# A two-layer graph network on one core: contiguous transposed one-hot, accumulators cleared on ScalarE, a third early gather, finer waits

**Profile.** How to read it: one execution, slowest core, us unless ns; L and a number is a source line. 1 busy time by engine, 2 the same in 40 slices (tenths; PEclk the granted TensorE clock), 3 DMA queues, 4 the chain that set the end, 5 groups by cost and what they waited for, 6 DMA issues and landing times.

```text
span 2362.9 us, 38679 instructions
## 1 busy us (share of the span) xinstructions
PE 1595.6 (68%) x10412; PEld 1417.3 (60%) x10412; DVE 1550.6 (66%) x5926; ACT 119.4 (5%) x320; POOL 1780.2 (75%) x1672
## 2 busy tenths in 40 slices
PE   4777877776787778674666666666666666666664
PEld 3666666665566667563565656565655656665654
DVE  6566575666656665645577776777677767777776
ACT  2000000000000000000000000000000000000000
POOL 7777777777777777773777787778777777777773
PEclk9777698778877877876787777777777777777786
DMA  4334343434444333423444444444444444444441
GB/s 120 118 117 125 107 132 109 125 116 123 118 118 122 118 115 115 125 87 90 119 130 125 121 120 128 124 126 124 126 126 122 125 124 125 121 124 125 122 123 49
DMA packets 190044, 279.26 MB, mean 118 GB/s; under 512 B 78062, under 2 KB 123269, under 8 KB 190006
## 3 DMA queue, kind: packets, MB, share of 16 engines
q0 software_dynamic: 66560, 163.68, 24.4%
q1 hardware_dynamic: 103752, 100.66, 14.5%
q10 hardware_dynamic: 19693, 14.48, 2.3%
HBM read 263.98 MB, written 14.69 MB: 118 GB/s over the span
## 4 chain that ended last, share of the span: by engine, by line
POOL 53%; issue 19%; PE 16%; DMA 8%; DVE 1%; POOLq 0%; ACT 0%; DVEq 0%
POOL ring L204 27%; POOL ring L798 26%; PE ps L891 6%; DMA ring<-table,src_slot 5%; PE ps_agg L688 4%; PE ps L893 3%; DMA ring<-in_x_dram,src_slot 3%; PE ps_agg L904 1%; PE ps L467 0%; PE ps L469 0%; DVE S L856 0%; POOLq L314 0%; PE ps L468 0%; DMA q_parts<-q_blk 0%; DVE stats L322 0%
## 5 line engine op out<-in xcount | busy, mean ns | idle before, releaser
L798 POOL DMA_INDIRECT ring<-table,src_slot x832 | 979.0, 1177 | 286.8 <-issue 251.2
L204 POOL DMA_INDIRECT ring<-in_x_dram,src_slot x832 | 800.3, 962 | 259.3 <-issue 253.2
L891 PE MATMUL ps<-ring,ident 128*128 128x128 f32 x1664 | 524.7, 410 | 419.5 <-DMA ring<-table,src_slot 419.5
L688 PE MATMUL ps_agg<-S,ring 128*128 128x128 f32 x3328 | 526.6, 328 | 241.0 <-DMA ring<-in_x_dram,src_slot 234.3
L688 PEld LDWEIGHTS ps_agg<-S,ring 128*128 128x128 f32 x3328 | 495.5, 238 | 279.0 <-DMA ring<-in_x_dram,src_slot 253.4
L891 PEld LDWEIGHTS ps<-ring,ident 128*128 128x128 f32 x1664 | 378.6, 280 | 437.2 <-issue 394.0
L893 PE MATMUL ps<-q_win,ST 128*128 128x128 bf16 x2496 | 370.0, 274 | 0.0
L569 DVE SCALAR_TENSOR_TENSOR act_out<-ps,bcast 128x128 f32<-128x128 f32 x832 | 198.9, 298 | 229.1 <-PE ps L893 228.6
L893 PEld LDWEIGHTS ps<-q_win,ST 128*128 128x128 bf16 x2496 | 288.2, 130 | 35.3
L827 DVE TENSOR_SCALAR ST<-rel_bc,iota_p 128x1024 bf16<-128x1024 bf16 x104 | 260.6, 2509 | 0.1
L856 DVE TENSOR_SCALAR S<-iota_w,rel,weight 128x128 f32<-128x128 f32 x832 | 224.0, 357 | 5.6 <-ACT weight L575 3.8
(11 more groups left out here) (112 smaller groups left out, 1038.7 us busy)
## 6 DMA issues: line engine op xcount, KB each, us to landing
ring<-in_edge_attr_dram SPq DMA_DIRECT2D x103, 512.0 KB, 3.4
rel_bc<-rel_rows SPq DMA_DIRECT2D x104, 256.0 KB, 3.4
ring<-in_x_dram,src_slot POOLq DMA_INDIRECT x832
ring<-table,src_slot POOLq DMA_INDIRECT x832
q_win<-q_parts SPq DMA_DIRECT2D x104, 96.0 KB, 2.1
table<-tab_blk ACTq DMA_DIRECT2D x26, 242.0 KB
q_parts<-q_blk ACTq DMA_DIRECT2D x26, 181.5 KB
src_slot<-in_src_dram SPq DMA_DIRECT2D x206, 4.0 KB, 1.5
```

Of the source, the lines that this page charges most:

```text
L204: nc.gpsimd.indirect_dma_start(out=ring[:, u, j * D:(j + 1) * D], out_offset=None, in_=x, in_offset=bass.IndirectOffsetOnAxis(ap=src_slot[ ...
L688: last = nc.tensor.matmul(ps_agg[u % 2][:, at:at + W], ring[:, u, lhs_at + j * D:lhs_at + (j + 1) * D], S[:, u, j, :], start=j == 0, stop= ...
L798: nc.gpsimd.indirect_dma_start(out=ring[:, u, 2 * j * D:2 * (j + 1) * D], out_offset=None, in_=table, in_offset=bass.IndirectOffsetOnAxis( ...
L891: nc.tensor.matmul(cols, ident[:, :], ring[:, u, (2 * j + 1) * D:(2 * j + 2) * D], start=True, stop=False)
```

**Starting point.**

| what | value |
|---|---|
| time, median of 3 runs | 2357.73 us (2357.71 to 2360.64) |
| span of the profiled execution | 2362.9 us |
| busy: PE, PEld, DVE | 68%, 60%, 66% |
| busy: ACT, GpSimd (POOL) | 5%, 75% |
| layer 0, 60 to 600 us: PE, DVE, POOL busy | 395.8, 327.2, 409.2 us of 540 |
| layer 1, 1300 to 1800 us: PE, DVE, POOL busy | 325.7, 361.8, 397.6 us of 500 |
| granted TensorE clock in these two | 0.80 and 0.79 of full |
| first and last gather of layer 1 begin | 1094.8 and 2326.1 us |

**Reference program.**

```python
# layer 0
msg = concat([x[src], edge_attr]) @ W_msg.T + b_msg
h = segment_sum(msg, dst) / max(deg, 1)
x = layernorm(x + relu(concat([x, h]) @ W_app.T + b_app))
# layer 1
h = relu(concat([x[src], x[dst]]) @ W1 + b1)
w = sigmoid(h @ W2 + b2)[:, 0]
agg = segment_sum(w[:, None] * x[src], dst)
x = layernorm(x + layernorm(x + agg) * gamma + beta)
```

**Change tried.**

`rel_nat` is stored tile by tile, so that the relative destinations of a broadcast row stand in the order in which `ST` holds them; VectorE then writes `ST` contiguously where before it wrote one element in every 128. A small `zero` tile replaces the clearing of `acc_x` on VectorE in the prologue, and ScalarE clears the three accumulators from it; before layer 1 ScalarE clears `acc_x` pair by pair, where VectorE cleared it whole. GpSimd gathers three groups instead of two in the prologue. In layer 0 TensorE does the edge half of a group one step ahead; the products go to a PSUM bank of their own and wait for each cut by itself; the two stores of a pair have semaphores of their own, and GpSimd waits for `table` alone. At the ends of both layers a few phases change places. The cut diff:

```diff
@@ -38,7 +38,7 @@
 REST_P, REST_J = REST // TILES, REST % TILES
 SLOTS = 4
 TURNS = G // SLOTS
-EARLY = 2
+EARLY = 3
 PEELED = 3
 W = 128
 PAIRS = TURNS
...
@@ -228,7 +230,6 @@
                     sp.dma_start(ring[:, u, GE:2 * GE], edge_g[u]).then_inc(edge_in[u], DMA)
                 sp.wait_ge(dve_pro, 4)
                 sp.dma_start(rel_rows, rel_nat[:, :]).then_inc(rel_out, DMA)
-                sp.wait_ge(rel_out, DMA)
             @block.gpsimd
             def _(pool):
...
@@ -244,10 +245,10 @@
             @block.vector
             def _(dve):
+                nc.vector.memset(zero[:, :], 0.0).then_inc(zero_ok, 1)
                 nc.vector.memset(dst_nat[:, :], N - 1).then_inc(memset_ok, 1)
                 nc.vector.memset(ones[:, :], 1.0).then_inc(memset_ok, 1)
                 nc.vector.memset(no_node[:, :], NO_NODE)
-                nc.vector.memset(acc_x[:, :], 0.0).then_inc(acc_zero, 1)
                 dve.wait_ge(iota_ok, 2)
                 nc.vector.tensor_copy(iota_w[:, :], iota_i[:, :])
                 nc.vector.tensor_copy(iota_p[:, :], iota_pi[:, :])
...
@@ -263,7 +264,9 @@
                 dve.wait_ge(dve_pro, 2)
                 nc.vector.tensor_scalar(base[:, :], low[:, :], float(BASE_MAX), None, ALU.min).then_inc(dve_pro, 1)
                 dve.wait_ge(dve_pro, 3)
-                nc.vector.tensor_scalar(rel_nat[:, :], dst_f[:, :], base[:, 0:1], None, ALU.subtract).then_inc(dve_pro, 1)
+                nc.vector.tensor_scalar(rel_nat[:, :].rearrange("g (j p) -> g p j", j=TILES),
+                                        dst_f[:, :].rearrange("g (p j) -> g p j", j=TILES),
+                                        base[:, 0:1], None, ALU.subtract).then_inc(dve_pro, 1)
                 nc.vector.tensor_scalar(base_l[:, :], ones[0:G, :], base[:, 0:1], None, ALU.mult)
                 nc.vector.tensor_tensor(spread[:, :], high[:, :], base[:, :], ALU.subtract)
                 nc.vector.tensor_tensor(fits[:, 1:2], low[:, :], floor[:, :], ALU.is_ge).then_inc(dve_pro, 1)
...
@@ -293,9 +296,10 @@
             @block.scalar
             def _(act):
-                act.wait_ge(acc_zero, 1)
-                nc.scalar.copy(acc_e[:, :], acc_x[:, :])
-                nc.scalar.copy(acc_deg[:, :], acc_x[0:1, :])
+                act.wait_ge(zero_ok, 1)
+                for acc, n in ((acc_x, D), (acc_e, D), (acc_deg, 1)):
+                    nc.scalar.copy(acc[0:n, :].rearrange("p (k w) -> p k w", w=W),
+                                   zero[0:n, :].unsqueeze(1).to_broadcast([n, WINDOWS, W]))
                 act.wait_ge(pe_pro, 1)
                 nc.scalar.copy(wT[:, :, :].rearrange("p a b -> p (a b)"), ps4[0][:, :])
                 nc.scalar.copy(bcast[:, 0:3, :].rearrange("p a b -> p (a b)"), ps4[1][:, 0:3 * D])
...
@@ -373,8 +377,7 @@
             if there(t - 1):
                 act.wait_ge(mix, t)
             for to, of, n in ((n_x, acc_x, D), (n_e, acc_e, D), (n_deg, acc_deg, 1)):
-                last = nc.scalar.copy(to[0:n, :], of[0:n, bass.ds(PN * t, PN)])
-            last.then_inc(cut, 1)
+                nc.scalar.copy(to[0:n, :], of[0:n, bass.ds(PN * t, PN)]).then_inc(cut, 1)
         def pe_x0(pe, t, final=False):
...
@@ -396,17 +399,19 @@
         def pe_products0(pe, t):
-            pe.wait_ge(cut, t + 1)
-            if there(t - 1):
-                pe.wait_ge(parts, t)
-            hs = ps4[0][:, 0:PN]
+            pe.wait_ge(cut, 3 * t + 1)
+            if there(t - 1):
+                pe.wait_ge(prod_cp, t)
+            hs = ps_hs[:, 0:PN]
             nc.tensor.matmul(hs, waT, n_x[:, :], start=True, stop=False)
+            pe.wait_ge(cut, 3 * t + 2)
             nc.tensor.matmul(hs, wbT, n_e[:, :], start=False, stop=False)
+            pe.wait_ge(cut, 3 * t + 3)
             nc.tensor.matmul(hs, b_msg_row, n_deg[:, :], start=False, stop=True).then_inc(prod, 1)
         def act_products0(act, t):
             act.wait_ge(prod, t + 1)
-            nc.scalar.copy(turned[:, 0:PN], ps4[0][:, 0:PN]).then_inc(prod_cp, 1)
+            nc.scalar.copy(turned[:, 0:PN], ps_hs[:, 0:PN]).then_inc(prod_cp, 1)
         def pe_mix0(pe, t):
...
@@ -464,9 +469,14 @@
                 pe.wait_ge(p_cp, t)
             for v in range(2):
                 x1_v, cols = x1T[:, BN * v:BN * (v + 1)], slice(v * D, (v + 1) * D)
-                nc.tensor.matmul(ps4[0][0:BN, cols], x1_v, w1_sb[:, D:2 * D], start=True, stop=True)
                 nc.tensor.matmul(ps4[3][0:BN, cols], x1_v, w1_sb[:, 0:D], start=True, stop=False)
                 last = nc.tensor.matmul(ps4[3][0:BN, cols], ones[0:1, 0:BN], b1_row, start=False, stop=True)
+            last.then_inc(pq_p, 1)
+            if there(t - 1):
+                pe.wait_ge(parts, t)
+            for v in range(2):
+                x1_v, cols = x1T[:, BN * v:BN * (v + 1)], slice(v * D, (v + 1) * D)
+                last = nc.tensor.matmul(ps4[0][0:BN, cols], x1_v, w1_sb[:, D:2 * D], start=True, stop=True)
             last.then_inc(pq, 1)
         def dve_parts0(dve, t):
...
@@ -485,14 +495,14 @@
             nc.vector.tensor_tensor(lo, q_rest[:, :, :], mid, ALU.subtract).then_inc(parts, 1)
         def act_store0(act, t):
-            act.wait_ge(pq, t + 1)
-            if there(t - 1):
-                act.wait_ge(tab_out, 2 * DMA * t)
+            act.wait_ge(pq_p, t + 1)
+            if there(t - 1):
+                act.wait_ge(tab_out, DMA * t)
             nc.scalar.copy(tab_blk[:, :, D:2 * D], ps4[3][0:BN, 0:2 * D].rearrange("p (v d) -> p v d", v=2)).then_inc(p_cp, 1)
             act.wait_ge(p_cp, t + 1)
             act.dma_start(pair_rows(table, t), tab_blk[:, :, :]).then_inc(tab_out, DMA)
             act.wait_ge(parts, t + 1)
-            act.dma_start(pair_rows(q_parts, t), q_blk[:, :, :]).then_inc(tab_out, DMA)
+            act.dma_start(pair_rows(q_parts, t), q_blk[:, :, :]).then_inc(q_out, DMA)
 
         def sp_x1_pair(sp, t):
...
@@ -558,7 +568,10 @@
             return nc.vector.tensor_tensor(into[:, bass.ds(at, W)], into[:, bass.ds(at, W)], psum_cols, ALU.add)
         def tables_stored(eng):
-            eng.wait_ge(tab_out, PAIRS * 2 * DMA)
+            eng.wait_ge(tab_out, PAIRS * DMA)
+
+        def parts_stored(eng):
+            eng.wait_ge(q_out, PAIRS * DMA)
         def dve_logits(dve, u, g, first_bank):
...
@@ -677,8 +690,8 @@
                         step(i, u)
                 for u in range(SLOTS):
                     step(TURNS - 1, u)
+                dve_parts0(dve, PAIRS - 2)
                 sums(TURNS - 1, SLOTS - 1)
-                dve_parts0(dve, PAIRS - 2)
                 for phase in (dve_sum0, dve_norm0, dve_parts0):
                     phase(dve, PAIRS - 1)
...
@@ -690,13 +703,9 @@
                                                 start=j == 0, stop=j == TILES - 1)
                     return last
-                def step(i, u):
+                def edges(i, u):
+
                     g = SLOTS * i + u
-                    if u == 0 and there(i - 2):
-                        pe_pq0(pe, i - 2)
-                    if u == 2 and there(i - 1):
-                        pe_x0(pe, i - 1)
-                        pe_products0(pe, i - 1)
                     pe.wait_ge(edge_in[u], DMA * (i + 1 + is_last(i, u)))
                     pe.wait_ge(s_ready, g + 1)
                     if there(g - 2):
...
@@ -704,13 +713,27 @@
                     summed(u, W, GE)
                     pe.wait_ge(sum_ready, g + 1)
                     nc.tensor.matmul(ps_agg[u % 2][0:1, 2 * W:3 * W], ones[:, 0:1], S_sum[:, u, :], start=True, stop=True)
+
+                def step(i, u):
+                    if u == 0 and there(i - 2):
+                        pe_pq0(pe, i - 2)
+                    if u == 2 and there(i - 1):
+                        pe_x0(pe, i - 1)
+                        pe_products0(pe, i - 1)
+                    if not is_last(i, u):
+                        edges(*ahead(i, u))
                     if u == 2 and there(i - 1):
                         pe_mix0(pe, i - 1)
+                    if is_last(i, u):
+                        pe_turn0(pe, PAIRS - 2)
+                        pe_x0(pe, PAIRS - 1, final=True)
+                        pe_pq0(pe, PAIRS - 2)
                     pe.wait_ge(gath0[u], TILES * DMA * (i + 1))
                     summed(u, 0, 0).then_inc(agg0, 1)
-                    if u == 3 and there(i - 1):
+                    if u == 3 and there(i - 1) and not is_last(i, u):
                         pe_turn0(pe, i - 1)
+                edges(0, 0)
                 for n in range(PEELED * SLOTS):
                     step(*divmod(n, SLOTS))
                 with pe.Fori(PEELED, TURNS - 1) as i:
...
@@ -718,12 +741,16 @@
                         step(i, u)
                 for u in range(SLOTS):
                     step(TURNS - 1, u)
-                pe_pq0(pe, PAIRS - 2)
-                pe_x0(pe, PAIRS - 1, final=True)
                 for phase in (pe_products0, pe_mix0, pe_turn0, pe_pq0):
```

(41 more changed lines are left out.)

**After the run.** Change in run time: -6.6%.

The changed kernel takes 2200.68 us, median of 4 runs (2199.15 to 2202.74), against 2358.57 us for the kernel before: a ratio of 0.9336, 95% interval [0.9323, 0.9349], so 157.9 us less. It lies inside the forecast range, 16.7 us above the forecast 2184 us.

The account below looks back on a forecast made before the run. GpSimd's issue of indirect gathers was taken to bound both layers. Gains of 164 + 3.5 + 3 + 1 + 2 = 173.5 us, taken from 2357.7 us, gave 2184 us, range 2160 to 2215 us.

Parts of the forecast that it names:

- The main cause: Layer 1: VectorE's 2.50 us one-hot blocks one gather in each of 104 groups; written contiguously it takes 0.3 to 0.75 us.
- Layer 1's term: Layer 1's gathers: excess over layer 0's mean is 179 us; some 15 us stay, about 164 us come back.
- TensorE's busy share: Layer 1: rises from 65% to some 75% as the period falls from 11.8 to 10.2 us, still behind GpSimd.
- the boundary between the layers: Last gathered sums to the products, 5.3 us: taking out the matmuls between gives about 3.5 us; finer waits 3 us more.
- the finer waits: Start of layer 1: its gathers no longer wait for the store of the parts, 2.85 us; gives 3 us.
- The tail's shorter chain: End of layer 0: matmuls taken out from between last sums and products, about 3.5 us, and finer waits, 3 us.
- The small terms: Third early gather at most 1 us, the end's reordering 2 us; the cleared accumulators lie off the path.
- The third group gathered early: Prologue: only moves work between GpSimd's two sides of a block boundary, at most 1 us; other engines wait for it.
- The end: End of the kernel: its reordering gives 2 us.

**Why the prediction was right, and where its terms were off.**

**The main cause was named rightly.** Making the transposed one-hot contiguous shortens one VectorE instruction per group from 2.50 us to 0.48 us, and with it the time for which it holds one of GpSimd's gathers, which follow one another with gaps of 0.30 us: the mean gather of layer 1 fell from 1.177 us to 0.959 us, times 832 is 181 us, and the stretch from layer 1's first gather to its last fell by 181.6 us. Put alone into the kernel before, this part gave 2180.4 us against 2358.2 us, more than the full change. In the kernel before, the slowest gather beside each of 101 one-hots took 2.29 to 3.21 us; what these took above the usual 0.946 us adds up to 183.5 us. In the changed kernel it adds up to 8.0 us. That a hold does not need a strided write was shown by adding one contiguous bf16 instruction of 6144 elements (1.82 us) per group to the changed kernel: its gathers rose to 1.118 us on average and the time to 2331.7 us. The length of the instruction is not the whole rule: with the strided write cut into eight short instructions the kernel still took 2352.1 us.

The Trainium skill, SBUF — State Buffer, section "Who interferes with whom", says that GpSimd and a VectorE instruction in a two-port mode exclude each other for the whole instruction, and the section on a wrong bandwidth-pool intuition puts the end of the block at about 115 ns after VectorE's end. The trace of the kernel before agrees with both: the gather that began at 1500.47 us and took 2.90 us ended 0.11 us after the one-hot that began at 1500.76 us and took 2.50 us. Whether these comparisons run in a two-port mode no trace shows. Per instruction the rule does not cover the eight short strided ones, 2.49 us in all, through which a gather was held to the end of the last.

**Layer 1's term was too small: 164 us forecast, 181.6 us measured.** The forecast took layer 0's mean gather, 0.962 us, as undisturbed and left 15 us of hold. Layer 0's mean contained a first gather of 7.2 us, and its median was 0.947 us. The changed layer 1 has a mean of 0.959 us and a median of 0.946 us, so the hold and all other excess that remain are worth only 11 us. The mis-sized pieces are thus the baseline, 832 x (0.962 - 0.946) = 13 us, and the remainder, 15 us where 11 us were measured; together they make about the 17.6 us. TensorE's busy share of a stretch of layer 1 (1300 to 1800 us) rose from 65% to 71%, where 75% were forecast, and stayed behind GpSimd's.

**The step that failed is the boundary between the layers.** The forecast took about 3.5 us off for the matmuls taken out from between the last sums and the products, and 3 us for the finer waits; it priced these against the old end of the sums and did not ask whether the new order of layer 0 keeps the sums at the gathers' pace. It doesn't. Measured, the stretch from layer 0's last gather to layer 1's first grew by 24.7 us. With the edge half of each group done one step ahead, TensorE stands at a wait for VectorE's accumulation (230.6 us in layer 0, 77 times), in front of work whose gather is long done, and the two engines take turns at 10.2 us a group where GpSimd gathers one in 10.0 us. The accumulation comes 12.9 us after a group's gathers in the 9th group and 30.9 us after them in the 97th, where it came 6.3 and 6.4 us after them before the change. The loop hides this lag, and it is paid where layer 1 must wait for layer 0's last rows. With the edge half moved back into its own step, and everything else as changed, GpSimd's wait between the layers fell from 58.2 us to 34.9 us and the time from 2200.7 us to 2174.8 us. The rival, that the third group gathered early makes the backlog, fell: with two groups gathered early the wait stayed at 55.9 us and the time at 2204.9 us, and the lag stopped growing at 28 to 32 us, about three groups, where the ring of four slots was used up.

**The tail's shorter chain was real and not a gain.** From the end of the last gathered sums to the first gather of layer 1 it took 25.4 us before and 19.9 us after, 5.5 us less and close to the 6.5 us forecast. But the matmuls that left this chain were put in front of the last sums, behind a load that takes 17 to 18 us to land. With the edge half back in its own step and this tail kept, the last accumulation came 17.4 us after the last gather, where it came 8.9 us after it before the change; from the last sums to the first gather of layer 1 it took 18.4 us instead of 25.4 us. So 8.5 us were lost ahead of the sums and 7.0 us won behind them, and GpSimd's wait was 34.9 us against 33.5 us. How the loss divides between the load and the matmuls was not tried.

**The small terms.** The first gather of the kernel took 1.11 us where it took 7.20 us, and layer 0's last gather began 6.9 us earlier; the forecast had at most 1 us for the prologue. With the one-hot change alone the first gather still took 7.20 us, so the shortening comes with the other parts; that the 5.39 us clearing of `acc_x` beside it was the cause was not tried alone. With the one-hot change alone the kernel took 2180.4 us, with all but the edge half ahead 2174.8 us: the difference, 5.6 us, is about the 6.1 us of that first gather, but the two intervals overlap, so what the other parts are worth stays open. The third group gathered early had no effect that its interval separates from zero. The end took 0.9 us more, where 2 us less were forecast; no run took its reordering apart.

That the sum came so near is partly luck, since the errors cancelled in part: 17.6 us more from layer 1 and 5.9 us more from the prologue against 31.2 us lost at the boundary and 2.9 us at the end.

**What to carry to other kernels.**

Where GpSimd's gathers are the limit, look in the timeline for the long ones and at what VectorE runs beside them: a bf16 instruction off the critical path can set the time through them. Here shortening it was the cure; cutting it into eight was none, and moving it to another engine was not tried. Doing work one step ahead is free only if its own wait can't hold back work that is ready behind it on the same queue; a lag built up this way does not show in GpSimd's pace in the loop and is paid at the next point where one stage must end before another begins.

**What the runs showed of the hardware beyond that.**

- A bf16 comparison of 128 x 1024 took 2.50 us with a step of 128 elements between writes and 0.48 us contiguous; 128 x 6144 contiguous took 1.82 us. The stride made the instruction longer, and the hold of the gather followed its length.
- Four contiguous ones in a row (1.68 us) raised the mean gather only from 0.959 to 0.986 us, one long one of 1.82 us to 1.118 us, and eight overlapping strided ones of 2.49 us in all gave 1.163 us. Gathers got through between the contiguous ones and never between the strided ones. That the larger overlap of the strided ones is the reason is an argument, not shown. The kernel before has one more case of it, two strided one-hots in a row, overlapping by 0.40 us, that held one gather through both:

```profile
1100.76 4.79 DVE L827 TENSOR_SCALAR ST<-rel_bc,iota_p 128x1024 bf16<-128x1024 bf16 x2
1101.09 4.58 POOL L798 DMA_INDIRECT ring<-table,src_slot  x1 [0.30 <-issue]
```

- Clearing 128 x 6400 float32 on VectorE for 5.39 us at the start of layer 1 left the gathers beside it at 0.95 us in the kernel before, so not every long VectorE instruction holds them.
- A load of 121 KB landed 17.28 us after its issue in the changed kernel, and 18.17 us after it with the edge half back in its own step. It was issued right behind the last group's edge load, which covers 97 of the partitions and one row more; no run took these two apart.
